# Six PSUM banks in one pool, four-way split latent value products, and a redrawn order of issue in a two-chain attention and feed-forward kernel

## The diff under test

It has four parts. The three banks of one chain and the three of the other become one pool of six, and each product has a fixed bank, its seat, from a table; TensorE waits for the product that held the seat last, of whichever chain. The value products of the four latent units, each 128 by 128 by 18, are issued as four products of 32 output rows, as those of the window units already were. SyncE no longer waits for the stores of a row inside the pipeline; one wait for the last row stands at its end. All tables of planned times and `STEP` are new.

```diff
-STEP = 178.945
+STEP = 177.9173333
 TIMES = {
...
+SEATS = {
+    "a": ("254203542054321052043524034510511415123514045345035030102525035230214135243515300531031003"
+          "4513421403035420250352105113200"),
+    "b": "331035134113500030533454325534522200",
+    "head": "54501230315415320432",
...
+    "feed": "033345204"}
...
+    def seat(self, product):
+        return self.number[product] % len(self.tiles) if self.seats is None else self.seats[product[1]]
+
     def bank(self, product):
-        return self.tiles[self.number[product] % len(self.tiles)]
+        return self.tiles[self.seat(product)]
...
         assert product == self.plan[self.taken], (product, self.plan[self.taken])
         self.taken += 1
-        n = self.number[product] - len(self.tiles)
-        for semaphore, value in self.outs[self.plan[n]].values() if n >= 0 else ():
+        seat = self.seat(product)
+        for semaphore, value in self.held.get(seat, {}).values():
             pe.wait_ge(semaphore, value)
+        self.held[seat] = self.outs[product]
         return self.bank(product)
...
                 for n in range(4):
-                    if u < LH // 2:
-                        last = nc.tensor.matmul(acc_a[:, at + 18 * n:at + 18 * n + 18], probT[:, n * P:(n + 1) * P], V_l[:, n, :],
-                                                start=True, stop=True, skip_group_check=True)
-                        continue
-                    i, tp = divmod((u - LH // 2) // 2, 2)
                     for w in range(P // WIN):
-                        V = V_b[:, 4 * (2 * tp + n // 2) + w, 2 * (2 * i + u % 2) + n % 2, :]
+                        if u < LH // 2:
+                            V = V_l[:, n, :]
+                        else:
+                            i, tp = divmod((u - LH // 2) // 2, 2)
+                            V = V_b[:, 4 * (2 * tp + n // 2) + w, 2 * (2 * i + u % 2) + n % 2, :]
                         last = nc.tensor.matmul(acc_a[WIN * w:WIN * w + WIN, at + 18 * n:at + 18 * n + 18],
                                                 probT[:, n * P + WIN * w:n * P + WIN * w + WIN], V,
                                                 start=True, stop=True, skip_group_check=True)
...
             sp.dma_start(out[row, :, :].rearrange("o (n p) f -> p (o n) f", p=P), x_f[:]).then_inc(f_stored, 16)
-            yield LAYER_AT + DEPTH * LAYER
-            sp.wait_ge(*nth(r, f_stored, 16))
...
-            b_all, f_all = (Banks(tiles, filled, in_order(*(entry for i in stages for entry in p(i))))
-                            for tiles, filled, p in ((banks[0:3], a_filled, plan), (banks[4:7], f_filled, plan_f)))
+            shared, held = [*banks[0:3], *banks[4:7]], {}
+            seats = {product: int(seat) for p, row in ((plan_a, SEATS["a"]), (plan_b, SEATS["b"]), (plan_head, SEATS["head"]),
+                                                       (plan_x, SEATS["f"]), (plan_y, SEATS["feed"]))
+                     for (_, product, _), seat in zip(p, row, strict=True)}
+            b_all, f_all = (Banks(shared, filled, in_order(*(entry for i in stages for entry in p(i))), seats, held)
+                            for filled, p in ((a_filled, plan), (f_filled, plan_f)))
...
                     merge(*(timed(times, stream, STEP * i) for i in stages for given, times, stream in stage(i) if given))
+                    sp.wait_ge(*nth(B - 1, f_stored, 16))
```

More of the change, by code:

```diff
@@ L62 @@
             "b": ((1.3, 2.3),
-                  (42.365, 43.365)),
+                  (-13.62627, -12.62627)),
             "head": ((0, 9.5, 12, 17, 29.6),
-                     (1.906, 2.01, 2.022, 3.774, 58.103)),
+                     (-15.12171, 8.59514, 10.05181, 18.6592, 69.16135)),
             "f": ((0, 8.1, 14.2),
-                  (-58.173, -57.23, -47.214)),
+                  (-76.6243, -60.87516, -48.15163)),
             "a": ((14, 34, 36, 56, 59, 83),
-                  (-94.497, -94.495, -74.582, -66.881, -62.324, -20.759)),
-            "finish": ((14.7, 131),
-                       (-43.238, -30.458))},
+                  (-117.93683, -108.734, -106.94609, -81.78519, -71.29696, -27.93752)),
+            "finish": ((14.7, 15.7),
+                       (-39.45796, -38.45796))},
         "gpsimd": {
             "gate": ((0, 1),
-                     (-3.563, -2.563)),
+                     (-47.04021, -46.04021)),
             "b": ((0.5, 1.5),
-                  (-1.197, -0.197)),
+                  (-4.97401, -3.97401)),
             "head": ((1, 2),
-                     (8.706, 9.706)),
[1 row of a table added]
             "f": ((5, 6.5, 10.4, 11.9, 15.8, 17.3, 21.2, 22.7, 47, 70, 71.5, 75.4, 76.9, 80.8, 82.3, 86.2, 87.7),
-                  (-99.925, -97.17, -91.762, -81.446, -77.232, -74.796, -68.842, -60.796, -34.104, 2.784,
-                   5.619, 29.9, 29.902, 32.913, 38.838, 51.635, 51.637)),
[2 rows of a table added]
             "feed": ((6.8, 7.8),
-                     (-109.504, -108.504))},
+                     (-115.0227, -114.0227))},
         "tensor": {
@@ L123 @@
                    101.2, 102, 102.4, 104, 105, 108, 110),
[16 rows of a table removed]
[20 rows of a table added]
             "feed": ((6.05, 6.425, 8.05, 8.55, 8.65, 9.05, 9.15, 9.55, 9.65, 9.7, 10.2, 10.7),
-                     (-113.979, -108.588, -101.615, -96.898, -93.955, -93.953, -93.951, -93.949, -93.947,
-                      -91.948, -91.336, -90.076))},
+                     (-119.98984, -114.2711, -106.73414, -103.91178, -103.90978, -103.90778, -103.90578,
+                      -103.90378, -103.90178, -103.89978, -100.51421, -93.56947))},
         "scalar": {
             "gate": ((112, 113),
[1 row of a table removed]
[1 row of a table added]
             "b": ((1, 2, 2.1, 2.2, 2.3, 2.4, 3, 3.2, 3.4, 6, 7, 7.4, 8, 8.4, 9, 9.4, 10, 10.4, 11, 11.4, 12,
                    12.4, 13, 13.4, 13.6, 14, 14.4, 15, 15.4, 16, 16.4, 17, 17.4, 18.4, 23, 24),
[4 rows of a table removed]
[4 rows of a table added]
             "head": ((4.6, 6.1, 29.05),
[1 row of a table removed]
[1 row of a table added]
             "f": ((1, 1.2, 1.4, 1.6, 1.8, 1.9, 2, 6.4, 6.6, 6.8, 7, 7.2, 7.3, 7.4, 11, 11.2, 11.8, 12, 12.2,
@@ L177 @@
                    96.4, 97.6, 98.8, 100, 101.2, 102.4, 104.6, 108),
[8 rows of a table removed]
[10 rows of a table added]
             "feed": ((6.175, 8.3, 8.55, 9.05, 9.55),
-                     (-114.592, -99.837, -96.573, -96.348, -96.326)),
+                     (-119.82581, -107.55224, -103.59258, -103.40648, -101.00127)),
             "finish": ((11.2, 12.2),
-                       (-83.962, -82.962))},
+                       (-93.02697, -92.02697))},
         "vector": {
             "gate": ((113, 113.2, 113.4),
[1 row of a table removed]
[1 row of a table added]
             "b": ((0, 0.2, 0.5, 1.5, 2.6, 3, 3.2, 3.5, 5.1, 5.2, 5.3, 5.35, 7.1, 7.2, 7.3, 7.35, 9.1, 9.2, 9.3,
@@ L219 @@
                    98.4, 99.6, 100.8, 102, 103.5, 105, 111),
[8 rows of a table removed]
[10 rows of a table added]
             "feed": ((6.55, 6.8, 7.1, 8.8, 9.3, 9.8, 10.725),
-                     (-105.971, -105.969, -104.995, -96.195, -95.19, -93.387, -88.954)),
+                     (-113.68945, -113.49199, -109.75291, -99.7432, -99.7412, -97.62405, -91.88652)),
             "finish": ((13.2, 13.4, 13.6),
-                       (-78.486, -53.487, -33.913))}}
+                       (-76.74182, -61.91878, -61.91678))}}
+SEATS = {
[3 more added lines that the diff above has]
+    "head": "54501230315415320432",
+    "f": ("150451305243052304031214124341450420024254245301445324051152302420342030532035420311432412"
+          "4311412041201312"),
+    "feed": "033345204"}
 B_AT = 5
@@ L290, with __init__ @@
 class Banks:
-    def __init__(self, tiles, filled, plan):
+    def __init__(self, tiles, filled, plan, seats=None, held=None):
         self.tiles, self.filled = tiles, filled
+        self.seats, self.held = seats, {} if held is None else held
         self.number, self.outs = {}, {}
```

## What the kernel has to compute

```python
x = L0_attn_x                                   # 16 x 512 x 128
xn = _layernorm(x); s = L0_attn(xn); g = _silu(L0_ffn(xn)); x = x + s * g
xn = _layernorm(x); s = L1_attn(xn); g = _silu(L1_ffn(xn)); x = x + s * g
# L0_attn: 16 heads of 8, full attention over 512 tokens
# L0_ffn:  8 experts, 128 -> 512 -> 128, gelu, the best expert of each token kept
# L1_attn: window attention (16 heads, blocks of 32), plus latent attention:
lsc = einsum('bhsd,bhnd->bhsn', GQ, GK) / sqrt(8)      # 8 heads, 64 latents
lp  = softmax(where(lmask, lsc, -inf)); rem = einsum('bhsn,bhnd->bhsd', lp, GV)
out = gate_l * local + gate_r * (rem @ r_out_w); return out @ w_out
# L1_ffn: two layers of window attention (8 heads of 64, windows of 64)
#         and a gated feed-forward 128 -> 2*341 -> 128
```

## The kernel as it stood

| what | value |
|---|---|
| time, median of 3 runs | 3555.17 us (3545.2 to 3562.67) |
| the profiled execution: its time | 3550.52 us |
| the profiled execution: its span | 3548.3 us |
| PE (TensorE matmul) busy | 3182.7 us, 90% of the span |
| PEld (TensorE weight load) busy | 1926.9 us, 54% |
| DVE (VectorE) busy | 2430.0 us, 68% |
| ACT (ScalarE) busy | 2326.6 us, 66% |
| POOL (GpSimd) busy | 1256.6 us, 35% |
| mean granted TensorE clock | 0.963 of full speed |

### One profiled run, no edit

How to read it: one execution, slowest core, us unless ns; L and a number is a source line. 1 busy time by engine, 2 the same in 40 slices (tenths; PEclk the granted TensorE clock), 3 DMA queues, 4 the chain that set the end, 5 groups by cost and what they waited for, 6 DMA issues and landing times.

```text
span 3548.3 us, 80373 instructions
## 1 busy us (share of the span) xinstructions
PE 3182.7 (90%) x32472; PEld 1926.9 (54%) x32472; DVE 2430.0 (68%) x5000; ACT 2326.6 (66%) x4738; POOL 1256.6 (35%) x799
## 2 busy tenths in 40 slices
PE   4788699999999999999999999999999999999976
PEld 4167545656464645556564646465555646464644
DVE  7521376767687786868686868778686868687643
ACT  1352267776777677777677776777777677777754
POOL 1711133333333334333333333343433333333443
PEclk8689879999999999999999999999999999999988
DMA  6235210101110101101011111010010101110000
GB/s 184 77 114 168 70 30 21 37 26 30 30 33 27 36 18 32 30 16 37 26 32 30 30 30 33 27 36 18 16 37 26 37 26 30 30 33 27 8 13 4
DMA packets 130446, 138.75 MB, mean 39 GB/s; under 512 B 17973, under 2 KB 112543, under 8 KB 129567
## 3 DMA queue, kind: packets, MB, share of 16 engines
q1 hardware_dynamic: 120368, 104.77, 11.1%
q0 software_dynamic: 9712, 28.85, 2.6%
HBM read 80.87 MB, written 35.39 MB: 33 GB/s over the span
## 4 chain that ended last, share of the span: by engine, by line
PE 63%; ACT 13%; DVE 6%; issue 2%; DMA 2%; SPq 1%; POOL 1%; ACTq 0%; POOLq 0%
PE bank L1679 5%; PE bank L1126 5%; PE bank L1113 5%; PE bank L1723 4%; PE bank L500 4%; PE bank L1097 4%; PE bank L1636 4%; ACT area L1741 3%; PE bank L1665 3%; PE bank L1646 3%; PE bank L1655 3%; PE bank L1374 3%; PE bank L1621 2%; PE bank L1729 2%; DVE nmax_a L1237 2%
## 5 line engine op out<-in xcount | busy, mean ns | idle before, releaser
L1182 ACT ACTIVATE prob_a<-bank 128x512 f32<-128x512 f32 x1024 | 580.8, 602 | 242.1 <-PE bank L1126 238.9
L1237 DVE TENSOR_REDUCE nmax_a<-bank 128x1 f32<-128x512 f32 x768 | 512.4, 687 | 144.3 <-PE bank L1097 139.2
L1588 POOL TENSOR_TENSOR rn<-ss,minus_half 128x16 f32<-128x16 f32 x128 | 403.4, 3152 | 391.5 <-DVE ss L1848 389.8
L1611 POOL TENSOR_TENSOR rs_f<-rs_f,minus_half 128x4 f32<-128x4 f32 x32 | 32.6, 1017 | 1151.5 <-DVE rs_f L975 1151.5
L1126 PE MATMUL bank<-Qst_a,Kst_a 74*128 74x512 bf16 x1024 | 383.9, 396 | 54.8 <-DMA Qst_a<-mT_a 25.7
L1594 POOL TENSOR_TENSOR turn_f<-turn_f 128x512 f32<-128x512 f32 x256 | 331.8, 1316 | 222.0 <-DVE turn_f L1853 222.0
L1741 ACT ACTIVATE area<-bank 128x512 f32<-128x512 f32 x640 | 356.5, 607 | 56.2 <-PE bank L1679 41.1
L1097 PE MATMUL bank<-Kst_a,Qst_a 72*128 72x512 bf16 x768 | 305.5, 398 | 9.9 <-DMA Kst_a<-dk_a 4.5
L1853 DVE TENSOR_TENSOR turn_f<-area,rotf 128x1024 f32<-128x1024 f32 x256 | 308.0, 1221 | 6.3 <-POOL area L1598 4.8
L1113 PE MATMUL bank<-prob_a,V_a 128*9 128x512 f32 x2048 | 280.9, 622 | 25.7 <-ACT prob_a L1182 22.8
L1860 DVE TENSOR_REDUCE nmax_f<-bank 128x4 f32<-128x512 f32 x256 | 168.8, 686 | 122.6 <-PE bank L1636 122.0
(11 more groups left out here) (289 smaller groups left out, 7050.9 us busy)
## 6 DMA issues: line engine op xcount, KB each, us to landing
Qst_a<-dq_a SPq DMA_DIRECT2D x192, 96.0 KB
Kst_a<-dk_a SPq DMA_DIRECT2D x192, 96.0 KB
dq_a<-prob_a SPq DMA_DIRECT2D x80, 128.0 KB
dk_a<-prob_a SPq DMA_DIRECT2D x48, 128.0 KB
area<-xs_d SPq DMA_DIRECT2D x39, 128.0 KB, 4.3
ys_d<-otok_f SPq DMA_DIRECT2D x39, 128.0 KB, 1.9
x_a<-in_x_in SPq DMA_DIRECT2D x16, 256.0 KB, 2.9
xs_d<-turn_f SPq DMA_DIRECT2D x4, 1024.0 KB, 9.9
```

The costliest lines, as they stand in the source:

```text
L1182: nc.scalar.activation(dst, bk.full(act, product)[0:rows, :], func, **kw).then_inc(a_emptied["act"], 1)
L1237: nc.vector.tensor_reduce(out=nmax_a[:, g, t, j:j + 1], in_=bk.full(dve, f)[:], op=ALU.max, axis=AX.X, negate=True).then_inc(emptied, 1)
L1588: nc.gpsimd.tensor_tensor(rn[:, t % 2], ss[:, t % 2], minus_half[:], ALU.pow).then_inc(f_root, 1)
```

## Expected

The prediction took TensorE to bound the pipeline: 3555 us less 35 for the split and 12 for the pool gave 3508, put at 3515 us because some turns into waits for ACT and DVE; range 3465 to 3565.

## On the chip

Faster: a run takes 2.6% less time than it did.

| what | before | after |
|---|---|---|
| time, median | 3556.58 us (10 runs, 3544.63 to 3562.67) | 3463.94 us (9 runs, 3450.61 to 3471.14) |
| ratio, 95% interval | 1 | 0.9742 (0.9725 to 0.9759) |
| the profiled execution: time, span | 3550.52, 3548.3 us | 3453.24, 3451.0 us |
| PE busy, share | 3182.7 us, 90% | 3121.9 us, 90% |
| DVE, ACT busy | 2430.0, 2326.6 us | 2466.8, 2314.0 us |

The kernel became 92.6 us faster (2.6%). The profiled spans differ by 97.3 us. Where they differ shows in the starts of the 16 projections of stream b, one a row (408.9 to 3305.9 us before, 404.1 to 3211.7 us after). The first starts 4.8 us earlier, the 15 periods between them take 2807.6 instead of 2897.0 us, and what follows the last takes 239.3 instead of 242.4 us. So 89 of the 97 us lie in the steady rows: over eight rows in mid-run a period is 187.8 us after and was 194.1 us before.

What follows compares the result with a forecast made beforehand.

Steps and rivals of the forecast that it cites:

- the 47 us of savings in its sum: Whole run: 35 us from splitting the latent value products plus 12 us from fewer bank waits, taken off 3555 us.
- The pool can only take away waits for a bank: TensorE's idle time: half of roughly 13 us of possible bank waits goes, 0.8 us a row, 12 us in all.
- The new order's planned 1.03 us a row: Order of issue: planned for 1.03 us less a row, counted within the same saving, nothing for fill and drain.
- The store wait costs about nothing: SyncE's wait for a row's store: some 13 us after its store in the old plan, so costing about nothing.
- The split saves 2.2 us a row, 35 us: Latent value products on TensorE: 32 a row, 4.0 us, become 128 at 14 ns, 1.8 us; 35 us over 16 rows.
- One row costs about 186.5 us: Row period of the old kernel: 16 stores span 2798 us, so about 186.5 us, not the old plan's 178.9.
- The way to slower: TensorE, working in order, waits 5 us a row longer for seats or inputs: 3600 us; slower by over 0.5%, chance 0.13.

## Afterwards

### Why the prediction was right in direction and too small

**The main cause.** The forecast was 3515 us, 40 less; the kernel took 3463.94 us, 92.6 less. The redrawn order of issue, together with the pool of six banks and its table of seats, made nearly all of the difference. With these alone, the value products still in one piece and SyncE's wait back in the stream, the kernel took 3471.03 us, 89 less than the 3560.05 of the kernel before in the same comparison, ratio 0.9732 (0.9700 to 0.9765), against 0.9742 (0.9725 to 0.9759) for the whole change. With the split and the moved store wait alone, in the old order, it took 3529.3 us, ratio 0.9912. In rows at full granted clock the order and the pool took a row from 192.5 to 187.5 us: 2.9 us of TensorE's idle time and 2.0 us of its busy time. Over eight rows idle time fell by 25 us: 16.1 us of waits for a bank and 13.7 us of waits for the copy of the row maxima went, and some 5 us of other waits came.

The direction was right partly by luck: of the 47 us of savings in its sum 35 were put on the split, which was worth 0 to 11, and 12 on the pool and the order, which alone made 89.

**The pool can only take away waits for a bank, the idle time is mostly for data, so 0.8 us a row or 12 us in all.** This is the step that failed. The kind of gain was right and its size was not. The prediction took two lines, 9.4 us before the row maximum and 3.8 us before the copy of V, for all waits for a bank, and halved them. The test is whether the product reads what the releaser writes, and by it nine lines were such waits: 37.8 us in eight rows, 4.7 a row. With the order and the pool alone 21.7 us are left, 2.0 us a row less; with the whole change 17.7 us, 2.5 a row less. The waits were many and short (0.2 to 0.5 us on average, the longest 0.7), and the list is headed by two waits for data.

**The new order's planned 1.03 us a row is part of the same saving.** This failed too: the order was put at nothing of its own. The period fell by 6.3 us a row (194.1 to 187.8), six times the difference of the plans. The new order also freed TensorE of the wait for the copy of the row maxima (1.7 us a row, see the next point). And with order and pool alone TensorE's busy time in a row fell by 2.0 us for the same products; 0.8 of it is in the windowed value products of stream f, the rest 0.1 to 0.4 a line over several lines. The trace names no wait there. That these are short waits inside what is counted as busy is argued, not shown.

**The store wait costs about nothing, since it is planned 13 us behind its store.** Wrong for the old order. A planned time only sets the place in the queue. SyncE came to the wait right behind the store's issue, stood until it had landed (19.0 us in eight rows), and the copy of the row maxima stood behind it, which TensorE needed (13.7 us). Moving the wait alone gave 34 us: 3521.86 us, ratio 0.9905 (0.9870 to 0.9939). In the new order it costs nothing that shows, as the next copy is issued 18.5 us behind the store.

**The split saves 2.2 us a row, 35 us.** The price was right: the value products fell from 60.3 to 44.0 us in eight rows, 2.04 a row (124 ns for one product, 14 to 15 ns for each of its four parts). What it is worth was wrong: alone it gave 11 us (ratio 0.9978, 0.9958 to 0.9997), with the moved wait nothing on top, and in the new order nothing beyond the spread. In the old order part of it came back as a wait for another copy, the keys of the first score product: none in the list of eight rows before, 5.9 us with the split alone and 5.6 with split and moved wait. In the rows in which that wait was 1.3 to 2.7 us the granted clock was 0.97 to 0.99 and they took 193.2 to 200.2 us; rows at 1.00 were 0.6 us shorter with the split alone and 0.9 us shorter with it beside the moved wait. These are readings of one execution each.

**One row costs about 186.5 us.** This divided the range of the 16 stores by 15; the last two gaps, 163.3 and 112.6 us, belong to the emptying pipeline. From starts in mid-run a row took 194.1 us. The sum didn't hang on it.

**The way to slower: TensorE stands longer for a seat, 3600 us.** It didn't happen, but the mechanism is real: with another table of seats and all else as after, the kernel took 4088.38 us, and with a pool in the old order, on seats drawn by the same rule, 3697.2 us.

**What stays open.** How the gain parts between order and pool. Both tables of seats that were drawn for the tests came from planned read-out times and were bad in both orders, so the old order with a good table was not measured; the new order on two rings of three banks wasn't tried. The two belong together in this kernel: the order was drawn for its seats.

### What to carry to other kernels

Sort an engine's waits by whether the waiting product reads what the releaser writes, and add up all lines that fail this test, short ones too: their sum is a first estimate of what better buffering can take from the idle time (here 37.8 us in eight rows, of which 16 to 20 went). Look the lines up in the source, since one tile can hold several buffers. Take savings on a busy engine that works in order as an upper bound; here 33 us of products came to 0 to 11 us, in part since TensorE then waited for another input, while a 3 us wait for a store in a queue that also feeds the engine was worth 34 us. A table of buffers has to be measured: two that were drawn from planned read-outs cost 168 and 624 us, while the one drawn together with its order gained. Whether a table drawn from measured read-outs does better was not tried.

### What the runs showed of the hardware

The granted clock fell where TensorE idled much. With the other seats, in a row of 234.9 us TensorE idled for 35.8 us, the mean granted clock was 0.91, and its busy time was 199.1 us; in a row after the change it idled 9.3 of 186.7 us at 1.00 and was busy 177.4 us for the same products. The clock has two levels, 1.2 and 2.4 GHz (with order and pool alone the same projection, `wk_s`, took 1061 ns near the start, at 404 us, and 592 ns at 580 us), so a mean of 0.91 is time at one mixed with time at the other, and the waits were paid again in slower products: over eight rows 1573.17 against 1428.09 us busy, 145 us more, beside 202 us more idle. The total of idle time doesn't settle it: with the pool in the old order TensorE idled 20 to 22 us a row, and the clock was 0.98 to 1.00. The Trainium skill, page "TensorE: Matmul & The Clock Gate", section "A second HAM failure mode: psum-queue depth-cycling", tells of a kernel that went through the PSUM banks, in which TensorE idled briefly and often between groups of matmuls and the clock went back and forth. The run with the other seats agrees in direction, and the run with the pool in the old order hardly shows it.

Even the well-filled kernels aren't free of it: rows of the kernel before took 192.4 to 193.6 us at a granted clock of 1.00 and 198.3 us at 0.97, with the same work. A difference of a few us between two versions should be read from rows at the same clock.
